# Self-attention of a decoder layer: yn transposes and output projection later in the turn, the squared denominator as a 65th column of the squares

## The chip, the cores and the metric

One core of one Trainium2 chip runs the whole layer. The metric is the device time of one execution in microseconds (us); less is better. Engines are named as in the profile: PE is TensorE, ACT ScalarE, DVE VectorE, POOL GpSimd, SP the queue that issues the DMAs of this stage.

## The reference

The layer is self-attention, cross-attention and a mixture of experts, each on a layer-normed input and added to x. Only the self-attention changes. For each of 32 sequences of 128 tokens, with 16 query heads, 8 key/value heads and a head size of 64:

```python
qkvg = layernorm(x) @ w_attn                  # 256 -> 16*64 q, 8*64 k, 8*64 v, 8 gates
s = rope(q) @ rope(k).T / 8
a = s**2 * exp(log_G[t] - log_G[s]), causal, divided by its row maximum
y = (a @ v) / (a.sum(-1) + 1e-6)
y = (y - mean(y)) / sqrt(var(y) + 1e-9) * ln_w     # over the 64 of a head
x = x + y @ w_proj
```

The kernel never divides by the denominator. The weights of v are centred beforehand, so the mean of y over a head is zero, and with num = a @ v and den = a.sum + 1e-6 the normed row is num * (sum(num^2) + 64e-9 * den^2)^-0.5, times a constant that is put into w_proj. The denominator comes out of the same matmul as num, as a 65th column, since v has a column of ones.

## The kernel before

`self_attention` goes through the 32 sequences in turns. In a turn PE works on three sequences at once: it projects the next one (`nxt`: xT, q0, q1, g, k, v, then the transposes QT0 to QT2 and the decay products D0 and D1), it attends for the current one (`cur`: scores, the transposes tr0 to tr3 of the weights, the products AV0 to AV3 with v), and it finishes the one before (`prev`: the transposes yT0 and yT1 of the normed rows `yn`, then `wproj`, the output projection). Apart from a first and a last turn there are 30 turns of this full kind ("mid"). Nothing schedules them: the order on each engine is the order in which its block is written, every engine runs its own instructions in that order, and semaphores tie the engines together.

The PSUM results go through a ring of four banks. The lists `orders` give the sequence of jobs that take a bank; a job may start only when the job four places ahead of it in the list has been read by ACT or DVE.

The steps of a turn that matter here, with the engine and line of before:

- DVE forms `xn`, the normed input (L760); PE transposes it (xT, L509); ACT and DVE split it into a high and a low part (L596, L769).
- ACT takes |scores| (L611, `abs`). DVE multiplies each group g of four heads by the decay (L675), takes the row maximum (L679) and its reciprocal (L681): `weigh`. POOL scales the rows (L833, `scale_rows`), PE transposes them (L468, tr), ACT squares them (L572, aT), PE multiplies by v (L478, AV).
- `take_rows` on ACT: from each AV bank, 4 heads of 65 columns, it writes the squares `sq` (L579) and a copy `y_sb` (L580).
- `spreads` on DVE: den from the 65th column (L695), its square (L698), the sum of the squares `ms` (L699), their sum `var_y` (L702). For groups 0 and 1 it stands at the end of a turn, for groups 2 and 3 at the start of the next.
- `normalise` on POOL: var_y to the power -0.5 (L844, `f_sb`), then yn = y_sb * f_sb (L846), for four groups one after another, ahead of `scale_rows` of group 0.
- yT0 and yT1 (L519) on PE; ACT casts them to a high part (L615), DVE forms the low part (L687, `take_yT`); wproj is 24 matmuls (L446 to L448, wp); DVE adds the result to x (L794).
- `rope` on DVE rotates q0, q1 and k (L661, L664), POOL adds the two products (L838).
- The gate: z on DVE (L799), ACT takes Abs, Exp and, behind a table load, Ln (L624 to L628, `sp`), DVE forms lg (L802) and d_lo (L411), POOL d_hi (L411), PE D0 and D1, and ACT, behind another table load, the decay of the next turn (L590).

The cross-attention begins, in blocks of its own for all engines, when the blocks of the self-attention have ended.

Of the kernel before, what the change touches and what calls it, by code (L numbers as in the profile page):

```python
# [6 lines left out]
ALU = mybir.AluOpType  # L7
# [296 lines left out]
def self_attention(nc, sh, x, w_attn, w_proj, ln_w2, rope_cos, rope_sin, cross_weights, cross_raw_in, xs_dram, xs_cleared):  # L304
# [6 lines left out]
    with ExitStack() as ctx:  # L311
        def sb(name, shape, dt=F32):
# [44 lines left out]
        aT = [sb(f"aT_{i}", [P, 4, P]) for i in range(2)]  # L357
        y_sb = sb("y_sb", [P, 16, HD + 1])
        sq = sb("sq", [P, 16, HD])
        ms = sb("ms", [P, 16])  # L360
        den = sb("den", [P, 16])
        den2 = sb("den2", [P, 16])
        var_y = sb("var_y", [P, 16])
# [19 lines left out]
            sem(n) for n in ("scores_done", "abs_done", "r_done", "rmax_done", "rinv_done", "b_done", "aT_done"))  # L383
        y_done, sq_done, ms_done, den_done, den2_done, var_done, f_done, yn_done = (
            sem(n) for n in ("y_done", "sq_done", "ms_done", "den_done", "den2_done", "var_done", "f_done", "yn_done"))
        yT_hi_done, yT_done, x_added = sem("yT_hi_done"), sem("yT_done"), sem("x_added")
# [8 lines left out]
                      "AV2", "QT2", "D0", "D1", "AV3"],  # L395
            "mid": ["xT", "yT0", "yT1", "q0", "tr0", "q1", "wproj", "tr1", "g", "k", "AV0", "v", "tr2", "AV1", "QT0",
                    "tr3", "QT1", "AV2", "QT2", "D0", "D1", "AV3"],
            "last": ["yT0", "yT1", "tr0", "wproj", "tr1", "AV0", "tr2", "AV1", "tr3", "AV2", "AV3"],
            "tail": ["yT0", "yT1", "wproj"],
# [42 lines left out]
        def _(pe):  # L442
# [61 lines left out]
            for it in turns(pe, B, 2, 2):  # L504
# [6 lines left out]
                if it.cur:  # L511
                    scores(it, 0)
                    scores(it, 1)
                if it.prev:
# [6 lines left out]
                if it.kind == "pro":  # L521
                    pe.wait_ge(wa_done, 1)
                if it.nxt:
                    pe.wait_ge(xT_done, it.b + 2)
                    qk_cols(it, "q0", 0, 512)
                if it.cur:
                    turn_rows(it, 0)
                if it.nxt:
                    qk_cols(it, "q1", 512, 512)
                if it.prev:  # L530
# [35 lines left out]
        def _(act):  # L566
# [26 lines left out]
            for it in turns(act, B, 2, 2):  # L593
# [12 lines left out]
                if it.cur:  # L606
                    for g in range(4):
# [3 lines left out]
                        nc.scalar.activation(abs_s[g][:], score_bank[g][:], ACT.Abs, scale=HD ** -0.5).then_inc(abs_done, 1)  # L611
                if it.prev:
                    for j in range(2):
                        bank = filled(act, it, f"yT{j}")
                        nc.scalar.copy(yT_hi[:, 4 * j:4 * j + 4, :].rearrange("p a b -> p (a b)"), bank[:, :]).then_inc(yT_hi_done, 1)  # L615
# [37 lines left out]
        def _(dve):  # L653
# [36 lines left out]
            def spreads(b, g):  # L690

                n, cols = 4 * b + (g + 1), slice(4 * g, 4 * g + 4)
                dve.wait_ge(sq_done, n)
                dve.wait_ge(y_done, n)
                nc.vector.tensor_scalar(den[:, cols].rearrange("p (h o) -> p h o", o=1), y_sb[:, cols, HD:HD + 1], 1e-6,  # L695
                                        (1e-9 * HD) ** 0.5, ALU.add, ALU.mult).then_inc(den_done, 1)
                dve.wait_ge(den_done, n)
                nc.vector.tensor_tensor(den2[:, cols], den[:, cols], den[:, cols], ALU.mult).then_inc(den2_done, 1)  # L698
                nc.vector.tensor_reduce(ms[:, cols], sq[:, cols, :], AX.X, ALU.add).then_inc(ms_done, 1)  # L699
                dve.wait_ge(den2_done, n)  # L700
                dve.wait_ge(ms_done, n)
                nc.vector.tensor_tensor(var_y[:, cols], den2[:, cols], ms[:, cols], ALU.add).then_inc(var_done, 1)  # L702

# [50 lines left out]
            for it in turns(dve, B, 2, 2):  # L754
# [74 lines left out]
        def _(pool):  # L829
# [10 lines left out]
            def normalise(b, g):  # L840
# [1094 lines left out]
```

## Time and profile before

| | us |
|---|---|
| device time, median of 3 runs | 1837.43 (1835.32 to 1842.12) |
| span of the profiled execution | 1868.9 |
| self-attention in it, about | 0 to 815 |
| length of one mid turn in it | 23.90 |

The profiled execution has no time of its own beside its span. The span is 31.5 us over the median of the runs, so rows of it are read for differences, and these are applied to the median. Rows of the trace that follow are of that one execution; "idle before" is the time an engine stood before an instruction, with what ended it.

### The profile page before, as it was taken

The page shows a single profiled execution, that of the slowest core. Times are in us where ns is not written, and L with a number is a line of the kernel's source. Part 1 is how long each engine was busy: PE and PEld are TensorE (multiplying, and loading weights), DVE is VectorE, ACT ScalarE, POOL GpSimd, SP SyncE. Part 2 cuts the span into 40 slices and gives each one's busy share as a digit, 9 for nine tenths or more (in the row PEclk, how much of TensorE's full clock was granted, in tenths as well). Part 3 has the DMA queues.
Part 4 walks back from the last instruction along what each step waited for, and adds up shares of the span by engine and source line. Part 5 has one row for each costly group of instructions (what it writes and reads, how often), then busy time and mean ns, then how long its engine had stood idle before and what let it go on. Part 6 is the DMA issues. An engine that isn't in the chain of part 4 may idle for free. (4 is left out here: it accounts for less than half of the span.)

```text
span 1868.9 us, 39661 instructions
## 1 busy us (share of the span) xinstructions
PE 1600.5 (86%) x12596; PEld 1418.0 (76%) x12629; DVE 1319.6 (71%) x2896; ACT 914.0 (49%) x1847; POOL 845.9 (45%) x837
## 2 busy tenths in 40 slices
PE   6788888888888888879999999999898469997890
PEld 4677777777777777768899989898887358886680
DVE  7888888888888888857777777778776542223332
ACT  4545555556566655534444444444454444443340
POOL 4667777777776776722222222222355251003405
PEclk8889999999999999979999999999999589999995
DMA  6700000000000000011000000000010322223423
GB/s 215 254 1 1 0 0 0 0 0 0 0 0 0 0 0 0 0 46 63 13 6 6 6 11 6 6 6 7 15 55 35 124 85 93 73 73 111 135 86 109
DMA packets 62087, 76.59 MB, mean 41 GB/s; under 512 B 6224, under 2 KB 54608, under 8 KB 62032
## 3 DMA queue, kind: packets, MB, share of 16 engines
q1 hardware_dynamic: 55888, 59.08, 9.7%
q0 software_dynamic: 6144, 16.79, 2.8%
q8 instruction: 33, 0.54, 0.1%
q14 instruction: 22, 0.18, 0.0%
HBM read 42.81 MB, written 33.03 MB: 41 GB/s over the span
## 5 line engine op out<-in xcount | busy, mean ns | idle before, releaser
L1465 POOL TENSOR_TENSOR p<-p,rden 128x512 f32<-128x512 f32 x128 | 131.2, 1046 | 377.5 <-DVE rden L1324 377.1
L1831 DVE TENSOR_TENSOR hT_lo<-ring,hT_hi 128x512 fp32r<-128x512 f32 x78 | 54.0, 692 | 205.6 <-ACT hT_hi L1775 188.0
L838 POOL TENSOR_TENSOR t<-t 128x512 f32<-128x512 f32 x96 | 135.0, 1407 | 96.2 <-DVE t L664 96.0
L1870 POOL DMA_INDIRECT yg<-ys_dram,take_at x64 | 61.6, 963 | 240.9 <-SPq L1664 136.7
L572 ACT ACTIVATE aT<-ring 128x512 f32<-128x512 f32 x128 | 78.7, 614 | 172.8 <-PE ring L468 172.8
L833 POOL TENSOR_TENSOR r<-r,rinv 128x512 f32<-128x512 f32 x128 | 132.2, 1043 | 63.0 <-DVE rinv L681 62.9
L844 POOL TENSOR_TENSOR f_sb<-var_y,pow_half 128x4 f32<-128x4 f32 x128 | 130.9, 1023 | 59.5 <-DVE var_y L702 59.5
L446 PE MATMUL ring<-wa_lo,xT_hi 128*128 128x512 f32 (+1 forms) x320 | 132.1, 413 | 6.7 <-DVE wa_lo L730 4.7
L478 PEld LDWEIGHTS ring<-v,aT 128*128 128x128 f32 x1024 | 130.7, 193 | 4.4 <-DVE t L664 0.9
L478 PE MATMUL ring<-v,aT 128*128 128x65 f32 x1024 | 129.6, 270 | 0.2 <-DVE t L664 0.2
L447 PE MATMUL ring<-wa_hi,xT_lo 128*128 128x512 f32 (+1 forms) x320 | 120.5, 377 | 0.0
L448 PE MATMUL ring<-wa_hi,xT_hi 128*128 128x512 f32 (+1 forms) x320 | 120.3, 376 | 0.0
L1220 ACT COPY pT<-ring 128x512 f32<-128x512 f32 x128 | 69.6, 592 | 102.1 <-PE ring L1112 102.0
L519 PE MATMUL ring<-ident,yn 128*128 128x128 f32 x256 | 44.7, 301 | 83.5 <-POOL yn L846 83.5
L1210 ACT ACTIVATE p<-p 128x512 f32<-128x512 f32 x128 | 81.3, 636 | 55.7 <-DVE p L1313 54.2
L675 DVE SCALAR_TENSOR_TENSOR r<-abs,decay 128x512 f32<-128x512 f32 x128 | 102.7, 802 | 4.2 <-ACT abs L611 4.0
L1740 PE MATMUL ring<-w_lo,hT_hi 128*128 x312 | 94.9, 304 | 8.2 <-ACT y_out L1786 7.9
L519 PEld LDWEIGHTS ring<-ident,yn 128*128 128x128 f32 x256 | 29.2, 150 | 94.6 <-issue 89.4
L1308 DVE TENSOR_REDUCE smax<-score 128x4 f32<-128x512 f32 x128 | 87.2, 682 | 18.4 <-PE score L1102 18.4
L1712 PE MATMUL ring<-w_lo,gT_hi 128*128 x156 | 67.3, 432 | 34.9 <-DVE gT_lo L1836 24.0
L846 POOL TENSOR_TENSOR yn<-y_sb,f_sb 128x256 f32<-128x256 f32 x128 | 89.7, 701 | 10.0
L1313 DVE TENSOR_TENSOR p<-score,smax 128x512 f32<-128x512 f32 x128 | 88.5, 692 | 7.5
(231 smaller groups left out, 5601.0 us busy)
## 6 DMA issues: line engine op xcount, KB each, us to landing
xg<-xs_dram SPq DMA_DIRECT2D x78, 128.0 KB
ys_dram<-y_out SPq DMA_DIRECT2D x78, 128.0 KB
raw<-in_w SPq DMA_DIRECT2D x2, 4096.0 KB, 15.0
xs_dram<-zero_row SPq DMA_DIRECT2D x1, 6016.0 KB, 28.2
c_sb<-in_ctx SPq DMA_DIRECT2D x16, 256.0 KB, 2.7
out<-yg SPq DMA_DIRECT2D x32, 128.0 KB
xs_dram<-zero_row SPq DMA_DIRECT2D x1, 3968.0 KB, 34.6
x_sb<-in_x SPq DMA_DIRECT2D x1, 3840.0 KB, 20.1
```

The lines of the kernel that those rows point to most:

```text
L446: nc.tensor.matmul(out, a_hi[:, k, :], w_lo[:, k, cols], start=(k == 0), stop=False)
L447: nc.tensor.matmul(out, a_lo[:, k, :], w_hi[:, k, cols], start=False, stop=False)
L448: last = nc.tensor.matmul(out, a_hi[:, k, :], w_hi[:, k, cols], start=False, stop=(k == K - 1))
L478: last = nc.tensor.matmul(bank[:, k * 65:(k + 1) * 65], aT[g % 2][:, k, :], v_sb[it.par][:, 4 * half + k, :], start=True, stop=True)
L675: nc.vector.scalar_tensor_tensor(out=r_sb[g][:], in0=abs_s[g][:], scalar=1e-30, in1=decay[it.par][:, 4 * half:4 * half + 4, :], op0=ALU.ad ...
L833: nc.gpsimd.tensor_tensor(r, r, rinv[:, 4 * g:4 * g + 4].rearrange("p (h o) -> p h o", o=1).to_broadcast([P, 4, P]), ALU.mult).then_inc(b_ ...
L838: nc.gpsimd.tensor_tensor(t1[j][:], t1[j][:], t2[j][:], ALU.add).then_inc(rope_added, 1)
L844: nc.gpsimd.tensor_tensor(f_sb[:, cols], var_y[:, cols], pow_half[:, 0:4], ALU.pow).then_inc(f_done, 1)
L846: nc.gpsimd.tensor_tensor(yn[:, 2 * g:2 * g + 2, :].rearrange("p c (h d) -> p (c h) d", d=HD), y_sb[:, cols, 0:HD], f_sb[:, cols].rearrang ...
L1313: nc.vector.tensor_tensor(p_sb[i][:], score_bank[i][:], smax[:, i, :].rearrange("p (h o) -> p h o", o=1).to_broadcast([P, 4, P]), ALU.subt ...
L1465: nc.gpsimd.tensor_tensor(p_sb[i][:], p_sb[i][:], rden[:, i, :].rearrange("p (h o) -> p h o", o=1).to_broadcast([P, 4, P]), ALU.mult).then ...
L1740: nc.tensor.matmul(bank[:, 0:D], hT_hi[u][:, k, :], lo, start=(k == 0), stop=False)
```

## The change

The 65th column is now squared on ACT, into a 65th column of `sq`: `Square(DEN_SCALE * den + den_eps)` with a scale that is a constant and a bias read from a [128, 1] tile `den_eps` (POOL fills it once). It is one more ACT instruction per group, and `sq_done` is signalled behind it. DVE's four instructions of `spreads` become one `tensor_reduce` over 65 columns, straight into `var_y`. `y_sb` loses its 65th column, so its copy reads 4 x 64 out of 4 x 65 columns; the reduction no longer waits for it, and POOL waits for it instead.

yT0 and yT1 move on PE from behind the scores to behind tr0, wproj from ahead of tr1 to behind it. ACT casts yT0 and yT1 behind the square of group 0 instead of ahead of it, DVE forms their low parts behind `weigh` of group 2 instead of behind that of group 1. The ring's lists follow. No DMA is touched.

```diff
+DEN_SCALE = (1e-9 * HD) ** 0.5
...
-        y_sb = sb("y_sb", [P, 16, HD + 1])
-        sq = sb("sq", [P, 16, HD])
...
+        y_sb = sb("y_sb", [P, 16, HD])
+        sq = sb("sq", [P, 16, HD + 1])
+        den_eps = sb("den_eps", [P, 1])
...
-            "mid": ["xT", "yT0", "yT1", "q0", "tr0", "q1", "wproj", "tr1", "g", "k", "AV0", "v", "tr2", "AV1", "QT0",
+            "mid": ["xT", "q0", "tr0", "yT0", "yT1", "q1", "tr1", "wproj", "g", "k", "AV0", "v", "tr2", "AV1", "QT0",
                     "tr3", "QT1", "AV2", "QT2", "D0", "D1", "AV3"],
...
-                nc.scalar.activation(sq[:, 4 * g:4 * g + 4, :], rows[:, :, 0:HD], ACT.Square).then_inc(sq_done, 1)
-                nc.scalar.copy(y_sb[:, 4 * g:4 * g + 4, :].rearrange("p a b -> p (a b)"), bank[:, 0:260]).then_inc(y_done, 1)
+                cols = slice(4 * g, 4 * g + 4)
+                nc.scalar.activation(sq[:, cols, 0:HD], rows[:, :, 0:HD], ACT.Square)
+
+                nc.scalar.activation(sq[:, cols, HD:HD + 1], rows[:, :, HD:HD + 1], ACT.Square, bias=den_eps[:, 0:1],
+                                     scale=DEN_SCALE).then_inc(sq_done, 1)
+                nc.scalar.copy(y_sb[:, cols, :], rows[:, :, 0:HD]).then_inc(y_done, 1)
...
                 dve.wait_ge(sq_done, n)
-                dve.wait_ge(y_done, n)
-                nc.vector.tensor_scalar(den[:, cols].rearrange("p (h o) -> p h o", o=1), y_sb[:, cols, HD:HD + 1], 1e-6,
-                                        (1e-9 * HD) ** 0.5, ALU.add, ALU.mult).then_inc(den_done, 1)
-                dve.wait_ge(den_done, n)
-                nc.vector.tensor_tensor(den2[:, cols], den[:, cols], den[:, cols], ALU.mult).then_inc(den2_done, 1)
-                nc.vector.tensor_reduce(ms[:, cols], sq[:, cols, :], AX.X, ALU.add).then_inc(ms_done, 1)
-                dve.wait_ge(den2_done, n)
-                dve.wait_ge(ms_done, n)
-                nc.vector.tensor_tensor(var_y[:, cols], den2[:, cols], ms[:, cols], ALU.add).then_inc(var_done, 1)
+                nc.vector.tensor_reduce(var_y[:, cols], sq[:, cols, :], AX.X, ALU.add).then_inc(var_done, 1)
...
                 if it.cur:
                     weigh(it, 2)
+                if it.prev:
+                    take_yT(it, 0)
+                    take_yT(it, 1)
```

The start of a mid turn on DVE, from `xn` to the low part of xT, before:

```order
L760 TENSOR_SCALAR xn<-x_sb,mean,rstd 128x256
L695 TENSOR_SCALAR den<-y_sb 128x4
L698 TENSOR_TENSOR den<-den 128x4
L699 TENSOR_REDUCE ms<-sq 128x4
L702 TENSOR_TENSOR var_y<-den,ms 128x4
L695 TENSOR_SCALAR den<-y_sb 128x4
L698 TENSOR_TENSOR den<-den 128x4
L699 TENSOR_REDUCE ms<-sq 128x4
L702 TENSOR_TENSOR var_y<-den,ms 128x4
L769 TENSOR_TENSOR xT_lo<-ring,xT_hi 128x256
```

and of the change, with the last two reductions of the turn before ahead of `xn`:

```order
L697 TENSOR_REDUCE var_y<-sq 128x4 x2
L755 TENSOR_SCALAR xn<-x_sb,mean,rstd 128x256
L697 TENSOR_REDUCE var_y<-sq 128x4 x2
L764 TENSOR_TENSOR xT_lo<-ring,xT_hi 128x256
```

Each run of four instructions has become one reduction.

DVE again, from `weigh` of group 1 (its first row) to the sum into x, before:

```order
L675 SCALAR_TENSOR_TENSOR r<-abs,decay 128x512
L679 TENSOR_REDUCE rmax<-r 128x4
L681 RECIPROCAL rinv<-rmax 128x4
L687 TENSOR_TENSOR yT_lo<-ring,yT_hi 128x512 x2
L661 TENSOR_TENSOR t_0<-ring,cos_sb 128x512
L664 TENSOR_TENSOR t_0<-ring,sin_sb 128x8x32 x2
L675 SCALAR_TENSOR_TENSOR r<-abs,decay 128x512
L679 TENSOR_REDUCE rmax<-r 128x4
L681 RECIPROCAL rinv<-rmax 128x4
L661 TENSOR_TENSOR t_1<-ring,cos_sb 128x512
L664 TENSOR_TENSOR t_1<-ring,sin_sb 128x8x32 x2
L794 TENSOR_TENSOR x_sb<-x_sb,ring 128x256
```

and of the change:

```order
L678 SCALAR_TENSOR_TENSOR r<-abs,decay 128x512
L682 TENSOR_REDUCE rmax<-r 128x4
L684 RECIPROCAL rinv<-rmax 128x4
L664 TENSOR_TENSOR t_0<-ring,cos_sb 128x512
L667 TENSOR_TENSOR t_0<-ring,sin_sb 128x8x32 x2
L678 SCALAR_TENSOR_TENSOR r<-abs,decay 128x512
L682 TENSOR_REDUCE rmax<-r 128x4
L684 RECIPROCAL rinv<-rmax 128x4
L690 TENSOR_TENSOR yT_lo<-ring,yT_hi 128x512 x2
L664 TENSOR_TENSOR t_1<-ring,cos_sb 128x512
L667 TENSOR_TENSOR t_1<-ring,sin_sb 128x8x32 x2
L789 TENSOR_TENSOR x_sb<-x_sb,ring 128x256
```

The two yT_lo rows have moved behind the first rotation (t_0) and `weigh` of group 2, and only the second rotation (t_1) now stands between them and the sum into x.

ACT over the boundary of two turns, from the rows of group 3 to the squares aT of groups 0 and 1, before:

```order
L579 ACTIVATE sq<-ring 128x256
L580 COPY y_sb<-ring 128x260
L596 CAST xT_hi<-ring 128x256
L611 ACTIVATE abs<-score 128x512 x4
L615 CAST yT_hi<-ring 128x512 x2
L572 ACTIVATE aT<-ring 128x512 x2
```

and of the change:

```order
L578 ACTIVATE sq<-ring 128x4x64
L580 ACTIVATE sq<-ring,den_eps 128x4
L582 COPY y_sb<-ring 128x256
L598 CAST xT_hi<-ring 128x256
L613 ACTIVATE abs<-score 128x512 x4
L570 ACTIVATE aT<-ring 128x512
L622 CAST yT_hi<-ring 128x512 x2
L570 ACTIVATE aT<-ring 128x512
```

One short square with den_eps stands between the squares and the copy of a group, ahead of xT_hi and abs, and the two casts of yT stand between the two aT.

## Rows read from the trace of the kernel before

**Rows 1.** The page's busy line, and one stretch of five mid turns by engine.

```profile
PE 1600.5 (86%) x12596; PEld 1418.0 (76%) x12629; DVE 1319.6 (71%) x2896; ACT 914.0 (49%) x1847; POOL 845.9 (45%) x837
...
300.00:420.00 120.00, 104.41 (x808) 91.50 (x813) 105.10 (x236) 70.61 (x150) 85.29 (x80) 1.00 0.00 0
```

**Rows 2.** POOL's timeline, d_hi of two turns, 24 turns apart: start, length.

```profile
185.80 1.90 POOL L411 TENSOR_TENSOR d_hi<-after,lg_hi 128x1024 fp32r<-128x1024 f32 x1 [0.40 <-DVE lg_hi L808]
...
759.36 1.90 POOL L411 TENSOR_TENSOR d_hi<-after,lg_hi 128x1024 fp32r<-128x1024 f32 x1 [0.40 <-DVE lg_hi L808]
```

**Rows 3.** Waits from 300 to 660 us: total, times, longest.

```profile
PE ring L519 <- POOL yn L846: 39.2, 15, 3.0
...
POOL f_sb L844 <- DVE var_y L702: 31.5, 15, 2.1
```

**Rows 4.** PE's timeline of one turn: yT1, q1, wproj. Start, length.

```profile
435.53 0.63 PE L519 MATMUL ring<-ident,yn 128*128 128x128 f32 x4 [2.92 <-POOL yn L846]
...
437.76 0.48 PE L446 MATMUL ring<-wa_lo,xT_hi 128*128 128x512 f32 x1
...
439.22 0.28 PE L446 MATMUL ring<-wp_lo,yT_hi 128*128 128x256 f32 x1
```

**Rows 5.** DVE's timeline of the same turn, from d_lo on.

```profile
424.28 2.91 DVE L411 TENSOR_TENSOR d_lo<-after,lg_lo 128x1024 fp32r<-128x1024 f32 x1
427.11 0.16 DVE L695 TENSOR_SCALAR den<-y_sb 128x4 f32<-128x4 f32 x1
...
427.38 0.41 DVE L699 TENSOR_REDUCE ms<-sq 128x4 f32<-128x256 f32 x1
427.90 0.16 DVE L702 TENSOR_TENSOR var_y<-den,ms 128x4 f32<-128x4 f32 x1
...
432.57 0.68 DVE L675 SCALAR_TENSOR_TENSOR r<-abs,decay 128x512 f32<-128x512 f32 x1
...
435.83 0.69 DVE L687 TENSOR_TENSOR yT_lo<-ring,yT_hi 128x512 fp32r<-128x512 f32 x1
...
437.70 0.69 DVE L661 TENSOR_TENSOR t<-ring,cos_sb 128x512 f32<-128x512 f32 x1
...
438.98 0.68 DVE L675 SCALAR_TENSOR_TENSOR r<-abs,decay 128x512 f32<-128x512 f32 x1
...
440.60 0.69 DVE L661 TENSOR_TENSOR t<-ring,cos_sb 128x512 f32<-128x512 f32 x1
...
442.35 0.42 DVE L794 TENSOR_TENSOR x_sb<-x_sb,ring 128x256 f32 x1 [0.40 <-PE ring L448]
442.69 1.16 DVE L675 SCALAR_TENSOR_TENSOR r<-abs,decay 128x512 f32<-128x512 f32 x1
```

**Rows 6.** ACT's timeline of the same turn: sp, abs, sp of the next.

```profile
422.86 0.21 ACT L628 ACTIVATE sp<-ez 128x8 f32<-128x8 f32 x1
...
431.25 2.06 ACT L611 ACTIVATE abs<-score 128x512 f32<-128x512 f32 x4 [0.26 <-PE score L460]
...
446.66 0.21 ACT L628 ACTIVATE sp<-ez 128x8 f32<-128x8 f32 x1
```

**Rows 7.** POOL's timeline of the same turn: f_sb, yn, scale_rows, rope sum.

```profile
428.20 1.02 POOL L844 TENSOR_TENSOR f_sb<-var_y,pow_half 128x4 f32<-128x4 f32 x1 [2.10 <-DVE var_y L702]
429.30 0.63 POOL L846 TENSOR_TENSOR yn<-y_sb,f_sb 128x256 f32<-128x256 f32 x1
...
432.63 1.10 POOL L846 TENSOR_TENSOR yn<-y_sb,f_sb 128x256 f32<-128x256 f32 x1
...
435.34 2.04 POOL L833 TENSOR_TENSOR r<-r,rinv 128x512 f32<-128x512 f32 x2
...
442.03 1.27 POOL L838 TENSOR_TENSOR t<-t 128x512 f32<-128x512 f32 x1 [0.22 <-DVE t L664]
```

**Rows 8.** ACT with and without tiles as bias and scale: timeline, then a group.

```profile
1349.07 0.60 ACT L288 ACTIVATE b_send<-x_sb,e_shift,e_rstd 128x256 f32<-128x256 f32 x1
1349.58 0.18 ACT L289 COPY b_send_at<-slot 128x2 int32<-128x2 int32 x1
1349.66 0.58 ACT L1231 CAST oT_hi<-ring 128x512 fp32r<-128x512 f32 x1
...
L579 ACT ACTIVATE sq<-ring 128x256 f32<-128x256 f32 x128 | 49.2, 384 | 2.6 <-PE ring L478 1.7
```

More of the change, by code:

```diff
@@ L357, in self_attention @@
         aT = [sb(f"aT_{i}", [P, 4, P]) for i in range(2)]
-        y_sb = sb("y_sb", [P, 16, HD + 1])
-        sq = sb("sq", [P, 16, HD])
-        ms = sb("ms", [P, 16])
-        den = sb("den", [P, 16])
-        den2 = sb("den2", [P, 16])
+        y_sb = sb("y_sb", [P, 16, HD])
+        sq = sb("sq", [P, 16, HD + 1])
+        den_eps = sb("den_eps", [P, 1])
         var_y = sb("var_y", [P, 16])
@@ L383, in self_attention @@
             sem(n) for n in ("scores_done", "abs_done", "r_done", "rmax_done", "rinv_done", "b_done", "aT_done"))
-        y_done, sq_done, ms_done, den_done, den2_done, var_done, f_done, yn_done = (
-            sem(n) for n in ("y_done", "sq_done", "ms_done", "den_done", "den2_done", "var_done", "f_done", "yn_done"))
+        y_done, sq_done, var_done, f_done, yn_done = (sem(n) for n in ("y_done", "sq_done", "var_done", "f_done", "yn_done"))
         yT_hi_done, yT_done, x_added = sem("yT_hi_done"), sem("yT_done"), sem("x_added")
@@ L395, in self_attention @@
                       "AV2", "QT2", "D0", "D1", "AV3"],
-            "mid": ["xT", "yT0", "yT1", "q0", "tr0", "q1", "wproj", "tr1", "g", "k", "AV0", "v", "tr2", "AV1", "QT0",
+            "mid": ["xT", "q0", "tr0", "yT0", "yT1", "q1", "tr1", "wproj", "g", "k", "AV0", "v", "tr2", "AV1", "QT0",
                     "tr3", "QT1", "AV2", "QT2", "D0", "D1", "AV3"],
-            "last": ["yT0", "yT1", "tr0", "wproj", "tr1", "AV0", "tr2", "AV1", "tr3", "AV2", "AV3"],
+            "last": ["tr0", "yT0", "yT1", "tr1", "wproj", "AV0", "tr2", "AV1", "tr3", "AV2", "AV3"],
             "tail": ["yT0", "yT1", "wproj"],
@@ L513, in _ @@
                     scores(it, 1)
+                if it.kind == "pro":
+                    pe.wait_ge(wa_done, 1)
+                if it.nxt:
+                    pe.wait_ge(xT_done, it.b + 2)
+                    qk_cols(it, "q0", 0, 512)
+                if it.cur:
+                    turn_rows(it, 0)
                 if it.prev:
@@ L520, in _ @@
                         last.then_inc(ring_filled, 1)
[L521 to L527, printed above, removed]
                 if it.nxt:
                     qk_cols(it, "q1", 512, 512)
+                if it.cur:
+                    turn_rows(it, 1)
                 if it.prev:
@@ L533, in _ @@
                     project(bank[:, 0:D], yT_hi, yT_lo, wp_hi, wp_lo, slice(0, D), 8).then_inc(ring_filled, 1)
-                if it.cur:
-                    turn_rows(it, 1)
                 if it.kind == "pro":
@@ L611, in _ @@
                         nc.scalar.activation(abs_s[g][:], score_bank[g][:], ACT.Abs, scale=HD ** -0.5).then_inc(abs_done, 1)
[L612 to L615, printed above, removed]
                 if it.kind == "first":
@@ L620, in _ @@
                     take_turn(it, 0)
+                if it.prev:
+                    for j in range(2):
+                        bank = filled(act, it, f"yT{j}")
+                        nc.scalar.copy(yT_hi[:, 4 * j:4 * j + 4, :].rearrange("p a b -> p (a b)"), bank[:, :]).then_inc(yT_hi_done, 1)
+                if it.cur:
                     take_turn(it, 1)
@@ L777, in _ @@
                     weigh(it, 1)
-                if it.prev:
-                    take_yT(it, 0)
-                    take_yT(it, 1)
                 if it.kind == "first":
@@ L788, in _ @@
                     weigh(it, 2)
+                if it.prev:
+                    take_yT(it, 0)
+                    take_yT(it, 1)
                 if it.nxt:
@@ L845, in normalise @@
                 pool.wait_ge(f_done, 4 * b + (g + 1))
-                nc.gpsimd.tensor_tensor(yn[:, 2 * g:2 * g + 2, :].rearrange("p c (h d) -> p (c h) d", d=HD), y_sb[:, cols, 0:HD],
+                pool.wait_ge(y_done, 4 * b + (g + 1))
+                nc.gpsimd.tensor_tensor(yn[:, 2 * g:2 * g + 2, :].rearrange("p c (h d) -> p (c h) d", d=HD), y_sb[:, cols, :],
                                         f_sb[:, cols].rearrange("p (h o) -> p h o", o=1).to_broadcast([P, 4, HD]),
@@ L855, in _ @@
             nc.gpsimd.memset(pow_half[:], -0.5).then_inc(const_step, 1)
+            nc.gpsimd.memset(den_eps[:], 1e-6 * DEN_SCALE).then_inc(const_step, 1)
             for v in v_sb:
                 nc.gpsimd.memset(v[:], 1.0).then_inc(const_step, 1)
-            pool.wait_ge(const_step, 8)
+            pool.wait_ge(const_step, 9)
             nc.gpsimd.affine_select(out=ident[:], in_=ident[:], compare_op=ALU.not_equal, fill=1.0, base=0,
@@ L869, in _ @@
                                     pattern=[[0, 4], [-1, P]], channel_multiplier=1).then_inc(const_step, 1)
-            pool.wait_ge(const_step, 12)
+            pool.wait_ge(const_step, 13)
             nc.gpsimd.tensor_copy(ident_b[:], ident[:]).then_inc(const_step, 1)
             nc.gpsimd.tensor_copy(until_r[:], until).then_inc(const_step, 1)
-            pool.wait_ge(const_step, 14)
+            pool.wait_ge(const_step, 15)
             pool.sem_inc(ident_done, 1)
```

## The prediction

> **What bounds the kernel now.** The page comes first. In the self-attention no engine is full: in the stretch from 300 to 420 us PE is busy 104.4 of 120 us and DVE 105.1, at a granted clock of 1.00 (2.4 GHz) [rows 1]. So the length of a turn is set by a loop of waits through several engines. It is 23.90 us: (759.36 - 185.80) / 24 [rows 2]. The list of waits shows where PE loses its time: 39.2 us in 15 turns, 2.6 us a turn, it stands at yT1 for POOL's last yn; and POOL, ahead of its normalisation, waits 2.1 us a turn for DVE's var_y [rows 3]. The timelines of one turn give the loop. DVE ends d_lo at 427.19 (424.28 + 2.91), has the first var_y at 428.06 [rows 5], POOL starts f_sb at 428.20 and is through with the four groups at about 435.38, just as scale_rows starts [rows 7]. Then yT1 goes on PE (435.53), wproj follows at 439.22 [rows 4], DVE adds into x at 442.35 after 0.40 us of waiting, weighs group 3 [rows 5], the gate chain passes ACT (sp at 446.66) [rows 6], and d_lo comes again. DVE is nearly without a gap on this way; that is the second, almost equally long loop.
>
> **The change part by part.** I follow one turn of the new order and set the clock to 0 at the start of sp on ACT (before: 422.86), because from there three engines run side by side.
>
> *DVE's reductions.* From the start of den to the end of var_y of one group it is 0.95 us (427.11 to 428.06) [rows 5]. One reduction remains; over 64 columns it takes 0.41 us (427.38) [rows 5], and I take the same for 65 (bounds: nothing more, and 0.16 us more, the length of a short instruction; the latter moves POOL's start, not DVE's, which waits for ACT). Some 0.5 us a group leave DVE, 2 us a turn. What hides them afterwards: DVE then stands waiting for ACT. POOL's f_sb of group 0 can start at 427.11 + 0.41 + 0.14 (the 0.14 from var_y's end to f_sb's start [rows 5, 7]) = 427.66, which is 4.80 on my clock, 0.54 us sooner.
>
> *ACT's four short squares.* No row shows a square of 4 columns with a bias tile. The nearest are these: a copy of 2 columns without one takes 0.18 us and lets the next start 0.08 us later; an Identity over 256 columns with a tile as bias and another as scale takes 0.60 us, against 0.384 us for a plain square over 256 columns, so 0.11 us for each tile, and it holds the next back for 0.51 us, so these 0.11 us are not overlapped [rows 8]. I take 0.08 + 0.11 = 0.19 us each, 0.76 us a turn. Bounds: 0.08 us (the tile costs nothing) and 0.28 us (0.18 + 0.11 with no overlap). The Trainium skill (ScalarE: Activation LUTs, What ACT_TABLE_LOAD costs) says that an instruction takes about 280 ns plus 0.833 ns a column when its bias is a pointer, that each pointer adds some 93 ns, and that neighbours overlap by 93 ns. By that, an estimate of 0.19 us, and the same sum; had the short copy been the right row, the turn would come out as in the second rival, so this rule speaks against the change, and the trace's rows with tiles agree with it.
>
> Is ACT on the path there? Between sp and abs ACT waited 0.26 us only, at the end, for the scores: 431.25 - 422.86 = 8.39 us, 8.13 us without that wait [rows 6]. With 0.76 us more, abs starts at 8.89, and ACT, not PE, is what it waits for (PE's scores allowed 8.39). abs takes 0.60 us (2.06 us hold four that overlap), the hand-over to DVE 0.10 us: DVE could start weigh of group 0 at 9.59. Before it was 9.71 (432.57) [rows 5]; so nearly all that DVE gains by its shorter reductions is lost to ACT.
>
> *A collision.* DVE's multiplication r<-abs,decay and POOL's sums do not run beside each other here: at 442.69 DVE starts one while POOL's sum of the rope runs (442.03 to 443.30), and it takes 1.16 us instead of 0.68, ending 0.55 us after POOL [rows 5, 7]. The other way round yn at 432.63, 0.06 us behind DVE's start at 432.57, takes 1.10 us. In the new turn yn of group 2 comes 432.63 - 428.20 = 4.43 us behind f_sb [rows 7], at 9.23, 0.36 us ahead of DVE's 9.59. Undisturbed yn takes 0.63 us (429.30) [rows 7], so it ends at about 9.84, and DVE's multiplication ends at 9.84 + 0.55 = 10.39 instead of 9.59 + 0.68 = 10.27: 0.12 us. The Trainium skill (SBUF - State Buffer, Who interferes with whom) has it so that a DVE instruction with two SBUF inputs contends with a GpSimd instruction that reads SBUF, and that issue order decides who blocks; the rows above agree, and without the rule the turn would be 0.12 us shorter.
>
> *yT on DVE.* From the end of the multiplication of group 0 to the end of weigh of group 1 it is 435.83 - 433.25 = 2.58 us, the first rotation takes 1.28 (437.70 to 438.98), weigh of group 2 1.62 (to 440.60), two yT_lo 0.69 each, with the hand-over 0.70 [rows 5]. So DVE has the second yT_lo at 10.39 + 2.58 + 1.28 + 1.62 + 1.40 = 17.27, and wproj starts 0.14 us later, at 17.41. Can it start then? POOL, from 9.84: f_sb 1.02 and yn 0.63 of group 3, some gaps, 11.5; scale_rows of group 0 1.02, held up by DVE's second multiplication to about 13.0 [rows 7]. tr0, yT0, yT1 on PE end at about 14.5 and ACT's cast at 15.2, ahead of DVE's first yT_lo at 15.87. PE, with q1 (1.46 us, 437.76 to 439.22 [rows 4]) and tr1 behind, is there at about 16.1 and waits over 1 us. So DVE's order holds wproj: behind the moved yT_lo stands what used to come after it.
>
> *From wproj on.* The sum into x starts 3.13 us after wproj's start (439.22 to 442.35) [rows 4, 5], at 20.54. What is behind it on DVE is weigh of group 3 and the gate z, and for z ACT waits, and so the decay of the next turn. From the sum to sp it was 446.66 - 442.35 = 4.31 us [rows 5, 6], of which 0.48 us (1.16 - 0.68) were the collision with the sum of the rope. That collision goes: the second rotation now runs while PE does wproj, and POOL's sum is through at about 20. So sp comes again at 20.54 + 3.83 = 24.37.
>
> **The sum.** 8.89 + 0.70 + 0.80 (multiplication with its wait) + 2.58 + 1.28 + 1.62 + 1.40 + 0.14 + 3.13 + 3.83 = 24.37 us a turn, against 23.90: 0.47 us more, 14 us in 30 mid turns. The profiled execution's 1868.9 us become 1883; applied to the median, 1837.4 + 14.1 = **1851.5 us**. The stages behind start when this one has ended, so the loss arrives in full. No DMA is moved, on SP's queue or POOL's.
>
> **The rivals.**
>
> *A faster kernel, 1821 us.* If DVE reached wproj's inputs no later than PE reaches wproj, moving yT would cost nothing, and the 0.54 us by which POOL starts earlier would be kept: 30 x 0.54 = 16 us. For it speaks that PE's longest wait is for just that yn [rows 3]. Against it: PE is at wproj at 16.1, DVE at 17.27; even with squares at no cost (0.76 us) and no collision (0.12 us) DVE would be later. It decides where 1.2 us leave the way from sp to the second yT_lo.
>
> *No change, about 1835 to 1839 us.* At 0.08 us for a short square abs starts at 8.47, DVE's multiplication at 9.17, just ahead of yn at 9.23; then POOL waits, not DVE. It ends at 9.85 instead of 10.39 and the turn has 23.83 us, 2 us less in 30 turns; a collision of weigh of group 2 with scale_rows, pushed back by this, can give 0.14 us a turn back. The start of the multiplication meets that of yn at 0.10 us per square. For it: ACT's short instructions without tiles; against it the rows with tiles.
>
> *Slower still, about 1859 us.* At 0.28 us a square, abs starts at 9.25, the multiplication at 9.95, behind yn, and ends at 10.63: 24.61 us a turn, 0.71 more, 21 us. Likewise if PE, which now waits at the border of two turns for DVE, turns out to need time of its own for the loop.
>
> **How the numbers follow.** This kernel's runs lie within 0.4% of each other, so about 0.5%, 9 us or 0.31 us a turn, is what can be told from no change. Forecast 0.50, of which a tenth may fall short of 0.5%; no change 0.27; faster 0.10; slower still 0.13. So faster 0.11, within 0.5% 0.30, slower 0.59. From the no-change rival's lower end to a little over the slowest case the range is 1833 to 1863; it leaves out the faster case and less than a tenth beyond the slowest. The forecast's own range is 1845 to 1856.
>
> **What would show it.** In the changed profile: turns of 24.2 to 24.6 us; PE's wait for yn gone, in its place about 2 us at tr0 for POOL's scale_rows and about 1 us at wproj for DVE's yT_lo; DVE waiting some 2 us for wproj ahead of the sum into x, and 2 us for ACT's squares of group 3; weigh of group 3 at 0.68 us; the short squares 0.28 us long, with no wait of ACT ahead of abs. Wrong would be the forecast if the short squares hold ACT for less than 0.10 us, if PE has no wait at wproj, or if yn and the multiplication do not meet.

## The result: 1.5% slower, twice the loss that was forecast

| | before, us | changed, us |
|---|---|---|
| device time, median | 1836.43 (4 runs, 1835.32 to 1842.12) | 1864.91 (4 runs, 1862.27 to 1867.91) |
| mean of the last 24 mid turns in the trace | 23.90 | 24.90 |
| those 24 turns | 22 of 23.3 to 24.0, two of 24.7 and 25.0 | 10 of 24.35 to 24.46, 14 of 25.1 to 25.3 |

The ratio is 1.015 (1.0127 to 1.0173): 28.5 us slower, where the forecast was 14 us and the range ended at 1863. Thirty mid turns of 1.00 us more make 30 us, and in the two traces the last d_hi comes 24.8 us later (807.56 for 782.72), so nearly all of the loss is in the turns. The two spans do not show it (1868.9 before, 1860.5 now): the profiled execution of before was 31.5 us above its timed runs, and the excess lies behind the self-attention, where it took 1086.2 us from the last d_hi to the end against 1052.9 now. So only rows of the self-attention are compared.

The changed page's busy line and the stretch that answers to [rows 1] (busy time and instructions of PE, PEld, DVE, ACT and POOL, then the granted clock of PE):

```profile
PE 1614.5 (87%) x12596; PEld 1428.1 (77%) x12629; DVE 1246.2 (67%) x2512; ACT 926.6 (50%) x1975; POOL 864.4 (46%) x838
...
300.00:420.00 120.00, 106.14 (x789) 92.28 (x793) 87.66 (x165) 70.89 (x167) 82.60 (x76) 0.96 0.00 0
```

DVE's busy time fell from 105.1 to 87.7 us in 120, as meant, and the kernel became slower. The last column but two is the other news: 0.96 instead of 1.00.

POOL's timeline, d_hi of the turns that answer to [rows 2], and three neighbours in between (start, length):

```profile
184.74 1.90 POOL L409 TENSOR_TENSOR d_hi<-after,lg_hi 128x1024 fp32r<-128x1024 f32 x1 [0.39 <-DVE lg_hi L803]
...
409.34 1.90 POOL L409 TENSOR_TENSOR d_hi<-after,lg_hi 128x1024 fp32r<-128x1024 f32 x1 [0.40 <-DVE lg_hi L803]
...
433.80 1.90 POOL L409 TENSOR_TENSOR d_hi<-after,lg_hi 128x1024 fp32r<-128x1024 f32 x1 [0.39 <-DVE lg_hi L803]
...
459.08 1.90 POOL L409 TENSOR_TENSOR d_hi<-after,lg_hi 128x1024 fp32r<-128x1024 f32 x1 [0.39 <-DVE lg_hi L803]
...
782.27 1.90 POOL L409 TENSOR_TENSOR d_hi<-after,lg_hi 128x1024 fp32r<-128x1024 f32 x1 [0.40 <-DVE lg_hi L803]
```

(782.27 - 184.74) / 24 = 24.90 us. But no turn has that length: 409.34 to 433.80 is 24.46 us, 433.80 to 459.08 is 25.28 us. There are two kinds of turn, and the forecast of 24.37 us is that of one of them.

**The short turn.** The list of waits from 300 to 660 us, which answers to [rows 3] (total, times, longest):

```profile
PE ring L466 <- POOL r L828: 37.7, 14, 2.7
...
DVE var_y L697 <- ACT sq L580: 34.2, 14, 2.4
DVE x_sb L789 <- PE ring L446: 30.6, 15, 2.3
...
DVE r L678 <- ACT abs L613: 3.8, 14, 0.3
...
PE ring L444 <- DVE yT_lo L690: 2.5, 5, 0.5
```

PE's wait for yn (39.2 us in [rows 3]) is gone, and one for POOL's scale_rows ahead of tr0 (37.7 us) has taken its place. DVE now stands for ACT's squares of group 3 (34.2) and for wproj (30.6). PE waits for DVE's yT_lo ahead of wproj in only 5 of 14 turns here, the short ones. The timelines of one short turn, ACT first, from sp to sp as in [rows 6]:

```profile
407.99 0.21 ACT L631 ACTIVATE sp<-ez 128x8 f32<-128x8 f32 x1
...
408.37 0.26 ACT L580 ACTIVATE sq<-ring,den_eps 128x4 f32<-128x4 f32 x1
408.52 0.37 ACT L582 COPY y_sb<-ring 128x256 f32<-128x256 f32 x1
...
416.16 0.42 ACT L598 CAST xT_hi<-ring 128x256 fp32r<-128x256 f32 x1
416.42 2.13 ACT L613 ACTIVATE abs<-score 128x512 f32<-128x512 f32 x4
...
432.45 0.21 ACT L631 ACTIVATE sp<-ez 128x8 f32<-128x8 f32 x1
```

A short square is 0.26 us long, but the copy behind it starts 0.15 us later. abs starts without a wait, right behind xT_hi and 8.43 us behind sp. Then POOL, with f_sb of group 0, and yn of groups 2 and 3 [rows 7]:

```profile
412.80 1.02 POOL L839 TENSOR_TENSOR f_sb<-var_y,pow_half 128x4 f32<-128x4 f32 x1 [1.56 <-ACT y_sb L582]
...
417.20 0.61 POOL L842 TENSOR_TENSOR yn<-y_sb,f_sb 128x256 f32<-128x256 f32 x1
...
419.31 1.16 POOL L842 TENSOR_TENSOR yn<-y_sb,f_sb 128x256 f32<-128x256 f32 x1
```

DVE, with the reduction of group 3, weigh of group 0, both yT_lo and the sum into x [rows 5]:

```profile
416.08 0.42 DVE L697 TENSOR_REDUCE var_y<-sq 128x4 f32<-128x260 f32 x1 [2.44 <-ACT sq L580]
...
417.31 1.06 DVE L678 SCALAR_TENSOR_TENSOR r<-abs,decay 128x512 f32<-128x512 f32 x1 [0.27 <-ACT abs L613]
...
423.96 1.29 DVE L690 TENSOR_TENSOR yT_lo<-ring,yT_hi 128x512 fp32r<-128x512 f32 x2
...
428.61 0.42 DVE L789 TENSOR_TENSOR x_sb<-x_sb,ring 128x256 f32 x1 [2.10 <-PE ring L446]
```

And PE, with tr0, yT0 and yT1, q1, tr1 and wproj [rows 4]:

```profile
421.52 0.66 PE L466 MATMUL ring<-ident,r 128*128 128x128 f32 x4 [2.69 <-POOL r L828]
422.01 1.04 PE L524 MATMUL ring<-ident,yn 128*128 128x128 f32 x8
422.81 0.47 PE L444 MATMUL ring<-wa_lo,xT_hi 128*128 128x512 f32 x1
...
424.28 0.60 PE L466 MATMUL ring<-ident,r 128*128 128x128 f32 x4
425.39 0.36 PE L444 MATMUL ring<-wp_lo,yT_hi 128*128 128x256 f32 x1 [0.51 <-DVE yT_lo L690]
```

Set on the prediction's clock, 0 at sp:

| | forecast | measured |
|---|---|---|
| abs of group 0 starts | 8.89 | 8.43 |
| multiplication of group 0 starts, and ends | 9.59, 10.39 | 9.32, 10.38 |
| yn of group 2 starts | 9.23 | 9.21 |
| second yT_lo ends | 17.27 | 17.26 (423.96 + 1.29 - 407.99 = 17.26) |
| wproj starts | 17.41 | 17.40 |
| sum into x starts | 20.54 | 20.62 |
| next sp | 24.37 | 24.46 |

**The long turn.** PE's timeline of the same jobs one turn later:

```profile
445.98 0.66 PE L466 MATMUL ring<-ident,r 128*128 128x128 f32 x4 [2.69 <-POOL r L828]
446.47 1.12 PE L524 MATMUL ring<-ident,yn 128*128 128x128 f32 x8
447.26 0.76 PE L444 MATMUL ring<-wa_lo,xT_hi 128*128 128x512 f32 x1
...
449.95 0.97 PE L466 MATMUL ring<-ident,r 128*128 128x128 f32 x4
450.65 0.38 PE L444 MATMUL ring<-wp_lo,yT_hi 128*128 128x256 f32 x1
```

and its granted clock (last column but two) in slices of 1 us of that stretch:

```profile
446.00:447.00 1.00, 1.00 (x9) 1.00 (x10) 1.00 (x4) 0.33 (x1) 1.00 (x2) 1.00 0.00 0
447.00:448.00 1.00, 1.00 (x7) 0.91 (x6) 0.96 (x2) 1.00 (x3) 1.00 (x1) 0.65 0.00 0
448.00:449.00 1.00, 1.00 (x4) 0.81 (x3) 0.96 (x3) 0.23 (x1) 1.00 (x2) 0.50 0.00 0
449.00:450.00 1.00, 1.00 (x4) 0.61 (x4) 0.70 (x2) 0.00 (x0) 0.61 (x1) 0.50 0.00 0
450.00:451.00 1.00, 1.00 (x8) 1.00 (x7) 0.72 (x2) 0.04 (x1) 0.00 (x0) 0.65 0.00 0
451.00:452.00 1.00, 1.00 (x11) 1.00 (x10) 0.63 (x2) 0.55 (x1) 0.29 (x1) 1.00 0.00 0
```

PE waits 2.69 us for POOL, just as in the short turn, and takes up tr0 at full clock. About 1.3 us later the granted clock is 0.50, one half of 2.4 GHz, while PE works without a gap; it is back at 1.00 in the slice from 451. In between the six matmuls of q1 take 2.69 us up to tr1 (447.26 to 449.95) instead of 1.47 (422.81 to 424.28 in the short turn). From tr0 to wproj it takes 4.67 us (445.98 to 450.65) instead of 3.87 (421.52 to 425.39). The 0.51 us that PE waited for yT_lo is used up, and wproj is 0.80 us late; the turn is 0.82 us longer (25.28 - 24.46).

In 7 of the 14 long turns the clock falls like this, 0.9 to 1.4 us behind the start of tr0. In the other 7, each of them right behind one of the first kind, it falls in the wait itself, in its last 0.5 us, and tr0 then starts slowly; PE's timeline of tr0 and wproj one turn further on:

```profile
471.25 1.12 PE L466 MATMUL ring<-ident,r 128*128 128x128 f32 x4 [2.69 <-POOL r L828]
...
475.96 0.36 PE L444 MATMUL ring<-wp_lo,yT_hi 128*128 128x256 f32 x1
```

From tr0 to wproj it is 4.71 us here, much the same loss. So two theories stood to be told apart: the time is lost to the new order of work by itself, or half of it to PE's clock, which the new order lets fall.

### The profile page after: what moved, and what is told of

Read it like the earlier page. It is cut to its first block and busy times, and to the rows that moved or that the text cites. A ratio compares the mean times of both kernels' runs of the same rounds, so it can differ in the third digit from the quotient of the medians.

```text
span 1860.5 us, 39264 instructions
## 1 busy us (share of the span) xinstructions
PE 1614.5 (87%) x12596; PEld 1428.1 (77%) x12629; DVE 1246.2 (67%) x2512; ACT 926.6 (50%) x1975; POOL 864.4 (46%) x838
## 5 line engine op out<-in xcount | busy, mean ns | idle before, releaser
L839 POOL TENSOR_TENSOR f_sb<-var_y,pow_half 128x4 f32<-128x4 f32 x128 | 142.1, 1110 | 43.7 <-ACT y_sb L582 43.7
L466 PE MATMUL ring<-ident,r 128*128 128x128 f32 x512 | 84.5, 291 | 85.9 <-POOL r L828 85.9
L466 PEld LDWEIGHTS ring<-ident,r 128*128 128x128 f32 x512 | 65.1, 150 | 109.4 <-POOL r L828 87.0
L842 POOL TENSOR_TENSOR yn<-y_sb,f_sb 128x256 f32<-128x256 f32 x128 | 94.6, 739 | 10.0
L697 DVE TENSOR_REDUCE var_y<-sq 128x4 f32<-128x260 f32 x128 | 50.1, 413 | 71.8 <-ACT sq L580 71.8
## 6 DMA issues: line engine op xcount, KB each, us to landing
raw<-in_w SPq DMA_DIRECT2D x2, 4096.0 KB, 14.9
```

The lines of the kernel that those rows point to most:

```text
L466: last = nc.tensor.transpose(bank[:, k * P:(k + 1) * P], r_sb[g][:, k, :], ident[:])
L839: nc.gpsimd.tensor_tensor(f_sb[:, cols], var_y[:, cols], pow_half[:, 0:4], ALU.pow).then_inc(f_done, 1)
```

## The experiments

Each kernel was timed beside the kernel before on the same chip, the first four on one and the last four on another. "Turn" is the mean of the last 24 mid turns in its trace, "short" the turn without a fallen clock.

| | median, us | before, us | ratio | turn | short |
|---|---|---|---|---|---|
| 65th column alone | 1853.61 | 1840.66 | 1.0074 (1.0049 to 1.0099) | 24.50 | 23.73 |
| order alone | 1862.24 | 1840.66 | 1.0113 (1.0086 to 1.0140) | 24.78 | 24.57 |
| change + 9 matmuls in the wait | 1850.31 | 1840.66 | 1.0050 (1.0036 to 1.0065) | 24.43 | 24.45 |
| q0 moved, one square | 1806.95 | 1840.66 | 0.9810 (0.9784 to 0.9835) | 23.20 | 22.82 |
| 65th column + 9 matmuls | 1827.99 | 1838.13 | 0.9943 (0.9926 to 0.9959) | 23.67 | 23.67 |
| q0 moved, one square + 4 matmuls | 1802.72 | 1838.13 | 0.9810 (0.9781 to 0.9838) | 22.83 | 22.83 |
| before + 7 matmuls | 1829.08 | 1838.13 | 0.9946 (0.9929 to 0.9963) | 23.76 | 23.76 |
| change + 9 matmuls, one square | 1837.84 | 1838.13 | 1.0001 (0.9989 to 1.0014) | 23.98 | 24.00 |

**The two halves by themselves.** The first kernel has the 65th column's part of the diff and the order of before; the second has the new order and the denominator of before.

```diff
 65th column alone: all lines of sq, y_sb, den_eps, var_y; not these:
-            "mid": ["xT", "yT0", "yT1", "q0", "tr0", "q1", "wproj", "tr1",
+            "mid": ["xT", "q0", "tr0", "yT0", "yT1", "q1", "tr1", "wproj",
 order alone: these and the blocks moved on PE, ACT and DVE; nothing of den
```

> The kernel before with the 65th column alone; yT and wproj stay where they were. Theory (the order makes the loss, the column is a small gain): POOL starts its normalisation 0.5 us sooner, ACT has 4 short squares of 0.15 us more, a turn of 23.4 to 23.6 us instead of 23.9, so 9 to 15 us less, ratio 0.992 to 0.995, and PE's clock stays at 2.4 GHz. Rival (the squares on ACT make the loss): a turn of 24.4 us or more, 15 us and more over before.

> The later yT and wproj alone, with the old den on DVE. Theory (the order makes the loss): the turn is 24.8 us where PE's clock stays up, 25.6 where it falls, about 25.2 in the mean; 27 us over before without the clock's share and 39 with it, ratio 1.015 to 1.022, so slower than the whole change. Rival (the squares on ACT make the loss): within 5 us of before.

The first was a miss: 13 us slower, not faster. Its undisturbed turn is shorter than before's, 23.73 us, as the theory wanted; but about two turns in five have 25.3 or 26.4 us. PE's timeline in one of 26.4 us (yT1, then wproj), and the windows from its wait on:

```profile
440.19 1.08 PE L517 MATMUL ring<-ident,yn 128*128 128x128 f32 x4 [2.90 <-POOL yn L841]
...
446.58 0.28 PE L444 MATMUL ring<-wp_lo,yT_hi 128*128 128x256 f32 x1
```

```profile
428.00:438.00 10.00, 9.06 (x87) 7.73 (x86) 7.04 (x12) 9.97 (x27) 7.81 (x9) 1.00 0.00 0
438.00:440.00 2.00, 0.00 (x0) 0.00 (x0) 1.92 (x4) 0.61 (x2) 1.92 (x2) 0.80 0.00 0
440.00:446.00 6.00, 5.81 (x18) 4.87 (x19) 3.85 (x9) 1.18 (x2) 2.63 (x4) 0.50 0.00 0
446.00:448.00 2.00, 2.00 (x16) 1.87 (x15) 1.95 (x5) 0.00 (x0) 2.00 (x2) 1.00 0.00 0
```

The clock falls inside PE's wait for yn here, and yT1 to wproj takes 6.39 us, against 3.69 us in [rows 4] (439.22 - 435.53): 2.70 us more, and the turn has 2.67 us more (26.40 - 23.73). In the turns of 25.3 us it falls at the end of the wait, at most 0.1 us ahead of yT1. So the clock can turn a shorter turn into a slower kernel, by itself; the filled wait below is the test of it.

The second kernel shows that the new order costs time with no short square at all: its undisturbed turn has 24.57 us, 0.67 us over before's mean. One turn in four has 25.4. It keeps its clock better than the change does, with a wait of 2.0 us at tr0. It missed its forecast too (24.8 us with the clock up and 25.2 in the mean; 24.57 and 24.78 were measured), and it is not slower than the whole change.

**Is it the clock?** If so, work for PE in the wait must make the kernel faster, though it adds instructions and gives nothing to anyone. In the change nine matmuls of 512 columns were put ahead of tr0; in the 65th column alone nine, and in the kernel before seven, between yT0 and yT1.

```diff
+                if it.nxt and it.prev:
+                    pe.wait_ge(abs_done, 4 * it.b + 1)
+                    for _ in range(9):
+                        nc.tensor.matmul(score_bank[0][:].rearrange("p a b -> p (a b)"), xT_hi[:, 0, :],
+                                         wa_hi[:, 0, 0:512], start=True, stop=True)
                 if it.cur:
                     turn_rows(it, 0)
```

> The changed kernel, with 9 matmuls of 512 columns more in each mid turn between q0 and tr0, where PE waits for POOL; they write a score bank that ACT has read already, and nobody reads what they write. Theory (PE's wait at tr0 lets its clock fall to 1.2 GHz 1.4 us later, and this makes 24.45 us turns into 25.3): with the wait filled no stretch at 1.2 GHz is left in the mid turns, each turn has 24.4 to 24.5 us, 12 to 15 us less than the changed kernel, ratio to before 1.006 to 1.010. Rival (the clock falls for another reason, or the long turns come from elsewhere): long and short turns as in the changed kernel, ratio 1.013 to 1.018, or slower still by the matmuls.

> The 65th column alone in the old order, with 9 matmuls of 512 columns more in each mid turn on PE between yT0 and yT1, where PE waits 2.9 us for POOL's last yn; their result is read by nobody. Theory (that kernel lost to before only because PE's clock fell to 1.2 GHz in two of five turns; its undisturbed turn is 23.73 us against 23.90): no stretch at 1.2 GHz in the mid turns, 23.7 us each, 5 to 9 us less than before, ratio 0.995 to 0.998. Rival (the loss has another cause, or PE's extra work costs as much): ratio 1.003 or more.

> The kernel before with 7 matmuls more in each mid turn between yT0 and yT1, where PE waits 2.4 to 2.9 us: a control. Theory (the filler costs nothing by itself and only keeps PE's clock; in the profiled execution of before the clock fell three times in the mid turns): 2 to 6 us less than before, ratio 0.997 to 0.999. Rival (the filler changes the time in another way): 1.003 or more, or below 0.994.

PE's timeline of the change with the nine matmuls (L520), then tr0 and wproj, and the granted clock over the mid turns:

```profile
435.46 2.24 PE L520 MATMUL score<-wa_hi,xT_hi 128*128 128x512 f32 x9
438.39 0.63 PE L466 MATMUL ring<-ident,r 128*128 128x128 f32 x4 [0.70 <-POOL r L833]
...
442.17 0.35 PE L444 MATMUL ring<-wp_lo,yT_hi 128*128 128x256 f32 x1 [0.45 <-DVE yT_lo L695]
```

```profile
210.00:750.00 540.00, 508.29 (x3760) 437.32 (x3784) 405.96 (x773) 319.13 (x752) 388.89 (x355) 1.00 0.00 0
```

The wait of 2.69 us is 0.70 us, tr0 to wproj takes 3.78 us, the clock is 1.00 from 210 to 750 us, and each of the 24 turns has 24.34 to 24.46 us. The kernel has 1850.31 us: 14.6 us less than the change by the medians, and within 1.2 us of the forecast that had left the clock out. The two were timed at different times: by the ratios to before (1.0150 and 1.0050) it is 18 us, by the last d_hi of the two traces (807.56 and 792.69) 14.9. The timed executions show the same as the traces: the mean granted clock of each lies at 0.942 to 0.947 for the change and at 0.959 to 0.961 with the matmuls. For the 65th column alone the gain is 25.6 us (1853.61 to 1827.99; 24 by the ratios), and its ratio passes from above 1 to below, a little further than forecast. The control was a miss: the kernel before was to gain next to nothing and gained 9 us. Its mean turn falls from 23.90 to 23.76, and in its trace the first turns are 5.3 us sooner as well (the d_hi of 185.80 in [rows 2] comes at 180.51), and there the mean granted clock from 20 to 138 us is 0.91 instead of 0.84. So even the tuned kernel lost some time to a half clock.

**ACT's short squares.** The change with its nine matmuls, and one square over all 260 columns of the bank; v's 65th column holds the scale, and the 1e-6 on the denominator is left out.

```diff
-                nc.scalar.activation(sq[:, cols, 0:HD], rows[:, :, 0:HD], ACT.Square)
-                nc.scalar.activation(sq[:, cols, HD:HD + 1], rows[:, :, HD:HD + 1], ACT.Square, bias=den_eps[:, 0:1],
-                                     scale=DEN_SCALE).then_inc(sq_done, 1)
+                nc.scalar.activation(sq[:, cols, :].rearrange("p a b -> p (a b)"), bank[:, 0:260], ACT.Square).then_inc(sq_done, 1)
...
-                nc.gpsimd.memset(v[:], 1.0).then_inc(const_step, 1)
+                nc.gpsimd.memset(v[:], DEN_SCALE).then_inc(const_step, 1)
```

> The changed kernel with its filler of 9 matmuls ahead of tr0, and with one square over 260 columns in place of two (the scale stands in the 65th column of v, the 1e-6 is left out). Theory (ACT's four short squares, 0.15 us each, set when abs starts, and by that whether DVE's multiplication or POOL's yn of group 2 comes first): abs starts 0.35 to 0.6 us sooner behind sp, DVE's multiplication takes 0.69 us instead of 1.06, a turn of 23.9 to 24.1 us instead of 24.45, 10 to 16 us less than the changed kernel with the filler, ratio to before 0.996 to 1.000. Rival (ACT is not on the path there): a turn of 24.4 us, ratio 1.004 to 1.006.

Its timelines of ACT (sp and abs), POOL (yn of group 2) and DVE (multiplication of group 0):

```profile
445.92 0.21 ACT L633 ACTIVATE sp<-ez 128x8 f32<-128x8 f32 x1
...
454.31 2.07 ACT L615 ACTIVATE abs<-score 128x512 f32<-128x512 f32 x4 [0.21 <-PE score L458]
```

```profile
455.13 1.16 POOL L844 TENSOR_TENSOR yn<-y_sb,f_sb 128x256 f32<-128x256 f32 x1
```

```profile
455.13 0.69 DVE L680 SCALAR_TENSOR_TENSOR r<-abs,decay 128x512 f32<-128x512 f32 x1 [0.57 <-ACT abs L615]
```

They start together, and now POOL is held up (1.16 us) and DVE is not (0.69). The turn is 0.45 us shorter than with the short squares (24.43 to 23.98). But it is not shorter for the reason that was expected: abs starts 8.39 us behind sp (454.31 - 445.92), only 0.04 us sooner than the 8.43 with the short squares where 0.35 to 0.6 were expected, because now it waits for PE's scores. The multiplication starts 9.21 us behind sp instead of 9.32 and ends at 9.90 instead of 10.38. So the squares cost the turn little by their own length; they cost it by letting yn start first.

**The way out.** What PE waits for is POOL's yn, so work that needs no yn belongs in front of yT. Here q0 alone goes ahead of yT0 and yT1; tr0 and wproj keep their places, yT_lo stands on DVE behind the first rotation, ACT keeps its order of before, and the 65th column with one square as above (the 1e-6 left out). The second kernel adds four matmuls in what is left of the wait.

```diff
-            "mid": ["xT", "yT0", "yT1", "q0", "tr0", "q1", "wproj", "tr1",
+            "mid": ["xT", "q0", "yT0", "yT1", "tr0", "q1", "wproj", "tr1",
```

> A version meant to beat both. PE does q0 ahead of yT0 and yT1 and nothing else moves on PE; DVE forms the low parts of yT behind the first rotation, ahead of weigh of group 2; ACT keeps the order of before. The 65th column of v holds the scale, so one square over all 260 columns replaces two; the 1e-6 that is added to the denominator is left out. Theory (a turn is the longest loop of waits, and PE has q0 to do while it waits for yn): 22.7 to 23.0 us a turn, 27 to 36 us less than before, ratio 0.980 to 0.986. Rival (any work put between the scores and wproj lengthens the turn, or PE's clock falls here too): not below the kernel with the 65th column alone.

> The kernel with q0 ahead of yT0 and yT1, the low parts of yT behind the first rotation and one square over 260 columns (1e-6 left out), with 4 matmuls more in each mid turn between yT0 and yT1, where PE waits 1.0 us. Theory: all turns 22.8 us, none of 24.3, 6 to 10 us less than without the filler, ratio to before 0.976 to 0.979. Rival (a filler as long as the wait delays yT1 as much as the clock gives back): as without it, 0.980 to 0.983.

PE's timeline, yT1 and tr0:

```profile
397.68 0.63 PE L522 MATMUL ring<-ident,yn 128*128 128x128 f32 x4 [0.99 <-POOL yn L838]
398.59 0.66 PE L466 MATMUL ring<-ident,r 128*128 128x128 f32 x4 [0.28 <-POOL r L824]
```

PE's wait for yn is 0.99 us where it was 2.92 [rows 4], its undisturbed turn has 22.82 us, and the kernel is 1.9% faster than before. The four matmuls take the remaining long turns away (24.3 us, 6 of 24), but by the ratios nothing is gained (0.9810 with and without), as the rival had it. The profiled execution without them took 1813 us, the longest of its four; its mean granted clock was 0.952, that of the other three 0.957 to 0.958, which suggests that the clock falls more often in some executions than in others; its mean turn of 23.20 us probably overstates the usual loss. How the 1.9% divides between the moved q0 and the one square was not tried.

## Why the prediction was wrong

- **The turn was right, in part by luck.** 24.37 us forecast, 24.45 us measured wherever PE keeps its clock; three errors in it do not show, because the collision hides them (see below). With the matmuls in the wait the kernel has 1850.31 us against the forecast 1851.5, but before had 1840.66 beside it, so its loss is 9.7 us where 14.1 were forecast: the first turns are shorter too (the d_hi of 209.13 in the trace of before comes at 206.39).
- **The step that failed** is a term put at nothing: PE's clock. The prediction read a granted clock of 1.00 in [rows 1], every time of PE in its sum is one at that clock, and no rival lets it fall. In 14 of 24 turns it fell to one half, at 0.82 us each; over all turns 24.90 - 24.45 = 0.45 us, 13.5 us in 30. The filled wait gives back 14.6 us and leaves no long turn, so this is shown. The remaining 15 us of the 28.5 are close to the forecast's 14.
- **DVE's order holds wproj**: right, with the second yT_lo at 17.26. The margin on PE was mis-sized: PE was ready at 16.89, not "about 16.1", and waited 0.51 us, not "over 1 us". The prediction's own terms give 16.6 (14.5 + 1.46 for q1, and 0.63 for tr1 if it takes as long as the four transposes of yT1 in [rows 4]; it took 0.60), and tr0 to yT1 ended 0.3 us later than forecast (422.81 - 407.99 = 14.82). This matters in the long turn, where PE is 1.31 us late (0.80 + 0.51) and only 0.51 are covered; the margin that was forecast (17.41 - 16.1) would by these numbers have covered the fall; no run tried it.
- **ACT's short squares**: forecast 0.76 us in all, measured 0.45: xT_hi, just ahead of abs, starts 8.17 us behind sp (416.16 - 407.99) and in the trace of before 7.72 (430.58 - 422.86). Each holds the next instruction for 0.15 us, not 0.19, and the one of group 2 falls into a gap that ACT had there. Another 0.15 us of the 0.46 by which abs is early (8.43, not 8.89) is a misread wait: the idle 0.26 us ahead of abs [rows 6] count from xT_hi's end, but abs can start 0.26 us behind xT_hi's start, while xT_hi still runs. So ACT is hardly on the path there: PE's scores alone allow 8.39, 0.04 us less. The Trainium skill (ScalarE: Activation LUTs, What ACT_TABLE_LOAD costs) gave an estimate of 0.28 us for the length and 0.19 from one to the next; 0.26 and 0.15 are measured here, and the measurement stands.
- **The collision** made that good: the multiplication started 0.11 us behind yn, at 9.32, took 1.06 us and ended at 10.38, as forecast. Three errors (a square's price, the misread wait, and the 0.70 us from abs to the multiplication, which were 0.89) leave its start 0.27 us early, and this does not show because yn sets the end. By its own rows the prediction's undisturbed yn ends at 9.86 (9.23 + 0.63), not 9.84; this changes nothing.
- **The rivals.** "No change" needed squares below 0.10 us; with no short squares the turn is 23.98 us, not the 23.83 it named, and even then the kernel only equals before (with its wait filled, which before's is not). "Faster" needed PE to be late at wproj; DVE was later in every short turn.
- **By parts, all with the clock up**: before 23.76 us, the change 24.43, 0.67 us or 20 us in 30 turns. Of this 0.45 go with the short squares, nearly all of it through the collision (0.48 us at the end of the multiplication); the other 0.22 remain with one square. The order alone, with no short square, has 24.57, 0.81 more than before, so in the new order the 65th column gives back 0.14. The 65th column in the old order, short squares included, is worth 0.09 us (23.76 to 23.67).

What stays open is when the clock falls. The length of the wait alone does not decide: PE waits 2.69 us in both kinds of turn of the change, and up to 3.0 us in the kernel before [rows 3], 22 of 24 turns of which have 24.0 us or less. With 2.90 us in the 65th column alone it falls in about two of five, with 0.99 us in the kernel with q0 moved in 6 of 24. The falls are not scattered: in the change two long turns are followed by one or two short ones, and in the 65th column alone 26.4 and 25.3 us come together, with three undisturbed turns in between. What sets this pattern was not tried. Shown is only that the falls go when the wait is filled.

## What to carry over

A wait of PE in an otherwise busy loop has two prices, its length and what it costs when the granted clock falls during it or behind it; look for both, turn by turn, since a mean over turns (24.90 us) can hide two kinds (24.45 and 25.28). Moving the waiting work later is worth little when another engine's in-order queue then supplies it later still; move work forward that needs nothing from the late engine (q0 here; with the 65th column and one square, 1.9%). To separate a clock effect from an order effect, fill the wait with matmuls that nobody reads.

## What the runs showed of the hardware

- In the change the clock fell to 0.50 in 14 of 24 turns: in 7 of them 0.9 to 1.4 us after PE had taken up work again, in a stretch in which PE was busy throughout, in 7 in the last 0.5 us of a wait of 2.69 us. In the 65th column alone it fell within the wait of 2.90 us, up to 1.0 us before its end. The Trainium skill (TensorE: Matmul & The Clock Gate, HAM oscillation — how this bites in real kernels) tells of a kernel that falls back to half clock in every wait between its bursts of matmuls; here it is some turns and not others, with the same wait in both.
- More PE work made three kernels faster: 14.6, 25.6 and 9 us by the medians (18, 24 and 10 by the ratios), for about 2 us of matmuls a turn that nobody reads. In a fourth, with four such matmuls, the ratios show no gain.
- Which of two contending instructions is held up hangs on a tenth of a microsecond: DVE's multiplication takes 1.06 us when POOL's yn starts 0.11 us ahead of it, and yn takes 1.16 us, and the multiplication 0.69, when both start at once.
